# Attention and sorted-expert stages in one block, with fixed slots of 128 sorted rows

## The diff under test

The expert work moves into the attention block, as a fixed number of slots: NSLOT = (3125 + 8 x 127) // 128 = 32. After 20 attention tiles at least SURE = 12 full groups of 128 rows of one expert exist; a first table names them, and their slots are issued among the last two attention tiles' steps and behind them. A second table, made when all rows are counted, names the other 20 slots; a partly filled slot reads 128 rows that end at the expert's last row, and rows not its own get a node number out of bounds. Regions are headed by 128 blank rows, written during attention, in place of the pads. To know the out-degrees by tile 20, the 25 degree slices are worked in the first 21 turns (two a turn in turns 17 to 20). The expert bias comes in by a matmul of three bf16 parts, which GpSimd splits in the first stage. Row buffers number four and results three, in the two gather buffers G and G1. Buffers of the first stages lie over the weight buffers Wd, L1, L2, L3; the second block's expert weights are loaded from slot 12 on. The heavy variants become two skipped blocks behind the light one.

```diff
+SURE_AFTER = 20
...
+        L1 = s3w("L1", [128, NX, KC, C])
+        L2 = s3w("L2", [128, NX, KC, C])
+        L3 = s3w("L3", [128, NX, KC, C])
         weights2 = ExitStack()
         s2w = allocator(weights2)
         Wd = s2w("Wd", [128, NX, KH, C])
-        bdrow = s2w("bdrow", [128, NX, C])
+        bdparts = s2w("bdparts", [65, NX, C], BF16)
...
+                for parts, rest, n in ((b1parts[:, :], b1f, HID),
+                                       (bdparts[:, :, :].rearrange("p e c -> p (e c)"), bdf, NX * C)):
+                    for part in range(3):
+                        at = 32 * part
+                        chain(pool.tensor_copy(hi_part[:, 0:n], rest))
+                        chain(pool.tensor_copy(parts[at:at + 1, :], hi_part[at:at + 1, 0:n]))
+                        if part < 2:
+                            chain(pool.tensor_tensor(rest, rest, hi_part[:, 0:n], ALU.subtract))
...
+        SURE = -(-(SURE_AFTER * PT - NX * 127) // 128)
+        NSLOT = (N + NX * 127) // 128
+        LATE = NSLOT - SURE
+
+        def degree_slices(i):
+
+            if i > SURE_AFTER:
+                return ()
+            return (i, i + NT - SURE_AFTER - 1) if i > 2 * SURE_AFTER - NT + 1 else (i,)
+        slice_no = {part: n for n, part in enumerate(p for i in range(NT) for p in degree_slices(i))}
...
+            dst_rows = [L3f[0:PT, i * WIN // 2:(i + 1) * WIN // 2].bitcast(U16) for i in range(3)]
+            OHT = [L3f[0:PT, i * WIN // 2:(i + 1) * WIN // 2].bitcast(BF16) for i in range(3)]
+            OHs = [w[:, 0:ALL * MW].rearrange("p (j n) -> p j n", n=MW) for w in (L1f, L2f)]
+            rows = [w[:, ALL * MW:ALL * MW + ROW] for w in (L1f, L2f)]
...
+            rbuf = [Gf[1][:, 0:ROW], Gf[1][:, ROW:2 * ROW], Gf[0][:, 0:ROW], Gf[0][:, ROW:2 * ROW]]
+            HTb = [Gf[1][:, 2 * ROW + i * HID:2 * ROW + (i + 1) * HID].rearrange("p (k n) -> p k n", n=128)
+                   for i in range(2)]
+            x2 = [Gf[0][:, 2 * ROW + i * C:2 * ROW + (i + 1) * C] for i in range(3)]
+            hx, rest = [Gf[0][:, 2 * ROW + i * C:2 * ROW + (i + 1) * C] for i in (3, 4)]
...
+                        if 2 <= d < NX + 3:
+                            sp.dma_start(sorted_rows[(d - 2) * REG:(d - 2) * REG + 128, :]
+                                         .rearrange("p (a n) -> p a n", a=3),
+                                         blank.unsqueeze(1).broadcast_to([128, 3, ROW // 3]))\
+                                .then_inc(pf1["blanks_out"], 16)
...
+                    for s in range(NSLOT):
+                        if s == 0:
+                            sp.wait_ge(ex["tab_ready"], 1)
+                            for b in range(2):
+                                sp.wait_ge(sent_row[b], 16 * (SURE_AFTER // 2))
+                            sp.wait_ge(pf1["sums_done"], 3 * (NT - 1))
+                        if s == 2:
+                            sp.wait_ge(pf1["sums_done"], 3 * NT)
+                        if s == SURE:
+                            sp.wait_ge(ex["tab_ready"], 2)
+                            sp.wait_ge(sent_row[0], 16 * ((NT + 1) // 2))
+                            sp.wait_ge(sent_row[1], 16 * (NT // 2))
+                            sp.wait_ge(pf1["blanks_out"], 16 * (NX + 1))
+                        if s >= 4:
+                            sp.wait_ge(ex["turned"], 2 * (s - 4) + 2)
+                            sp.wait_ge(ex["x2_ready"], s - 3)
+                        at = sp.value_load(ttab[0:1, 1, s:s + 1], min_val=0, max_val=NX * REG)
+                        sp.dma_start(rbuf[s % 4], sorted_rows[bass.ds(at, 128), :]).then_inc(rin[s % 4], 16)
+                        if s >= SURE and s - SURE < NX:
+                            e = s - SURE
+                            for tile, w in ((L1, f1_W1), (L2, f1_W2), (L3, f1_Wo)):
+                                sp.dma_start(tile[:, e, :, :], w[e, :, :].rearrange("(k p) n -> p k n", p=128))\
+                                    .then_inc(experts_in, 16)
...
+                def scales(s):
+
+                    pool.wait_ge(ex["ids_ready"], s + 1)
+                    pool.indirect_dma_start(rsg[s % 4][:, :], None, rs_rows,
+                                            bass.IndirectOffsetOnAxis(ids[s % 6][:, :], 0),
+                                            bounds_check=N - 1, oob_is_err=False).then_inc(rs_got[s % 3], 16)
+
+                def results(s):
+
+                    pool.wait_ge(ex["low_ready"], s + 1)
+                    pool.indirect_dma_start(x2_rows, bass.IndirectOffsetOnAxis(ids[s % 6][:, :], 0), x2[s % 3], None,
+                                            bounds_check=N - 1, oob_is_err=False).then_inc(sent[s % 3], 16)
+                    pool.indirect_dma_start(table1, bass.IndirectOffsetOnAxis(ids[s % 6][:, :], 0), hparts[s % 3], None,
+                                            bounds_check=N - 1, oob_is_err=False).then_inc(sent[s % 3], 16)
...
+                    scatter(NT - 3)
+                    pool.wait_ge(ex["rs_sent"], 16)
+                    scales(0)
+                    scales(1)
+                    scatter(NT - 2)
+                    for s in range(NSLOT):
+                        if s + 2 < NSLOT:
+                            scales(s + 2)
+                        results(s)
+                        if s == 3:
+                            scatter(NT - 1)
...
+                def columns2_out(s):
+                    if s >= 2:
+                        act.wait_ge(ex["y_done"], s - 1)
+                    for half in range(2):
+                        act.wait_ge(ex["turned"], 2 * s + half + 1)
+                        act.activation(HTb[s % 2][:, half * (KH // 2):(half + 1) * (KH // 2), :],
+                                       hbanks[half][:, :].rearrange("p (k n) -> p k n", n=128),
+                                       ACT.Copy).then_inc(ex["turned_out"], 1)
+
+                def spread2(s):
+                    act.wait_ge(ex["var_ready"], s + 1)
+                    act.activation(std[:, 1:2], mv[:, 1, 1:2], ACT.Sqrt, bias=eps_ln[:, :]).then_inc(ex["std_ready"], 1)
+
+                def low_part(s):
+                    act.wait_ge(ex["rest_ready"], s + 1)
+                    act.activation(hparts[s % 3][:, C:2 * C], rest, ACT.Copy, scale=LOW).then_inc(ex["low_ready"], 1)
...
+                def turned(s):
+                    pe.wait_ge(rin[s % 4], 16 * (s // 4 + 1))
+                    if s == 0:
+                        pe.wait_ge(pf1["evicted"], STEPS * NT)
+                    for half in range(2):
+                        if s >= 1:
+                            pe.wait_ge(ex["turned_out"], 2 * (s - 1) + half + 1)
+                        for k in range(KH // 2):
+                            at = (half * (KH // 2) + k) * 128
+                            m = pe.transpose(hbanks[half][:, k * 128:(k + 1) * 128], rbuf[s % 4][:, at:at + 128],
+                                             ident[:, :])
+                        m.then_inc(ex["turned"], 1)
+
+                def expert(s):
+                    y = ybanks[s % 2][:, 0:C]
+                    e = pe.value_load(ttab[0:1, 0, s:s + 1], min_val=0, max_val=NX - 1)
+                    if s >= 2:
+                        pe.wait_ge(ex["x2_ready"], s - 1)
+                    if s == 0:
+                        pe.wait_ge(ex["rs_turned"], 1)
+                    pe.matmul(y, ones_b[0:65, :], one(bdparts, e), start=True, stop=False)
+                    for k in range(KH):
+                        if k % (KH // 2) == 0:
+                            pe.wait_ge(ex["turned_out"], 2 * s + k // (KH // 2) + 1)
+                        m = pe.matmul(y, HTb[s % 2][:, k, :], Wd[:, bass.ds(e, 1), k, :].rearrange("p a c -> p (a c)"),
+                                      start=False, stop=(k == KH - 1))
+                    m.then_inc(ex["y_done"], 1)
...
+                    inputs(c - 1)
+                    turned(0)
+                    hidden(c - 1)
+                    pe.wait_ge(weights2_in, 16 * NX)
+                    pe.wait_ge(ex["tab_ready"], 1)
+                    turned(1)
+                    expert(0)
+                    sums(c, 0)
+                    columns(c - 1)
+                    sums(c, 1)
+                    gate(c - 1)
+                    sums(c, 2)
+                    rank(c - 1)
+                    turned(2)
+                    expert(1)
+                    inputs(c)
+                    hidden(c)
+                    turned(3)
+                    expert(2)
+                    columns(c)
+                    turned(4)
+                    expert(3)
+                    gate(c)
+                    turned(5)
+                    expert(4)
+                    rank(c)
+                    for s in range(5, NSLOT):
+                        if s == SURE - 1:
+                            pe.wait_ge(ex["tab_ready"], 2)
+                        if s + 1 < NSLOT:
+                            turned(s + 1)
```

(138 more changed lines are left out.)

653 lines of the change are left out of this document (374 added, 279 removed).

## The program it belongs to

```python
edge_index = jnp.stack([src, dst])
x = x + gat(layernorm(x), edge_index, W, att_src, att_dst, bias)      # 4 heads of 64
# routed feed-forward, on xf = layernorm(x)
H = gelu(xf @ W1 + b1)                                                # 256 -> 1024
probs = softmax(H @ Wg + bg)                                          # 8 experts
assign = argmax(probs)
x = x + where(assign == e, probs[e] * (H @ Wd[e] + bd[e]), 0) over e  # 1024 -> 256
# second block, graph layer (what the expert stage prepares)
h = layernorm(x) * rsqrt(deg_out)
agg = segment_sum(h[src], dst)
x = x + normalize(relu(agg * rsqrt(deg_in) @ W + b))
# then a dense mixture of 8 three-layer experts
```

## The kernel as it stood

| | before |
|---|---|
| time, median of 3 | 1822.84 us |
| profiled execution | 1821.33 us, span 1819.5 us |
| PE (TensorE) busy | 1451.0 us (80%) |
| POOL (GpSimd) busy | 1001.0 us (55%) |
| DVE (VectorE) busy | 863.6 us (47%) |
| ACT (ScalarE) busy | 654.3 us (36%) |
| HBM read, written | 177.81 MB, 36.82 MB |

### One profiled run, no edit

How to read it: one execution, slowest core, us unless ns; L and a number is a source line. 1 busy time by engine, 2 the same in 40 slices (tenths; PEclk the granted TensorE clock), 3 DMA queues, 4 the chain that set the end, 5 groups by cost and what they waited for, 6 DMA issues and landing times. The chain is left out here.

```text
span 1819.5 us, 23305 instructions
## 1 busy us (share of the span) xinstructions
PE 1451.0 (80%) x7144; PEld 1133.9 (62%) x7145; DVE 863.6 (47%) x2259; ACT 654.3 (36%) x1303; POOL 1001.0 (55%) x993
## 2 busy tenths in 40 slices
PE   0992688888888888805777724999999999999997
PEld 0551566666666666504555513887788888888886
DVE  6763566666566666323444442434533434443331
ACT  0221344444444444401111101554544444443442
POOL 3003777777777777112333347767777667666400
PEclk9999988888888888858888875999999999999999
DMA  4014777755555554144443313333333233333200
GB/s 133 29 36 116 210 207 208 209 162 162 163 163 162 162 160 137 53 104 164 150 153 127 119 47 110 105 102 93 104 108 101 86 98 107 91 91 93 61 10 13
DMA packets 109852, 214.23 MB, mean 118 GB/s; under 512 B 34709, under 2 KB 69257, under 8 KB 109584
## 3 DMA queue, kind: packets, MB, share of 16 engines
q0 software_dynamic: 55248, 134.88, 25.6%
q1 hardware_dynamic: 47328, 70.92, 13.0%
q10 hardware_dynamic: 7168, 7.08, 1.2%
HBM read 177.81 MB, written 36.82 MB: 118 GB/s over the span
## 5 line engine op out<-in xcount | busy, mean ns | idle before, releaser
L762 POOL DMA_INDIRECT G<-table,src_all x425 | 410.1, 965 | 145.7 <-issue 125.3
L1878 POOL DMA_INDIRECT Wd<-table,src_all x204 | 224.7, 1101 | 103.7 <-issue 60.1
L1878 POOL DMA_INDIRECT G<-table,src_all x221 | 221.6, 1003 | 78.1 <-issue 72.3
L873 PE MATMUL bank<-G,OH 128*125 128x261 f32 x900 | 215.1, 389 | 9.9 <-DVE G L985 9.9
L1911 ACT ACTIVATE h<-bank,bns 128x250 f32<-128x250 f32 (+1 forms) x240 | 112.8, 521 | 230.7 <-PE bank L2002 230.7
L2002 PE MATMUL bank<-xF,L 128*128 128x250 f32 (+1 forms) x960 | 194.0, 345 | 1.0 <-ACT h L1911 1.0
L873 PEld LDWEIGHTS bank<-G,OH 128*125 128x125 f32 x900 | 167.1, 190 | 43.5 <-DVE G L985 10.2
L2024 PE MATMUL bank<-L,h 128*125 128x256 f32 x800 | 193.2, 380 | 0.0
L2013 PE MATMUL bank<-h,L 128*128 128x250 f32 (+1 forms) x960 | 192.3, 343 | 0.0
L2002 PEld LDWEIGHTS bank<-xF,L 128*128 128x128 f32 x960 | 163.3, 194 | 20.3 <-issue 3.7
L2013 PEld LDWEIGHTS bank<-h,L 128*128 128x128 f32 x960 | 160.0, 192 | 15.1 <-issue 1.7
(11 more groups left out here) (279 smaller groups left out, 2051.8 us busy)
## 6 DMA issues: line engine op xcount, KB each, us to landing
rbuf<-sorted_rows SPq DMA_DIRECT2D x30, 642.0 KB, 4.0
dst_row<-dst SPq DMA_DIRECT2D x25, 531.2 KB
G<-table,src_all POOLq DMA_INDIRECT x646, 2.8
Wd<-in_L_ffn_Wd_dram SPq DMA_DIRECT2D x8, 1024.0 KB, 18.0
sorted_rows<-pads SPq DMA_DIRECT2D x8, 642.0 KB, 8.7
L<-in_L_ffn_W_dram ACTq DMA_DIRECT2D x16, 256.0 KB, 3.1
Wd<-table,src_all POOLq DMA_INDIRECT x204, 2.8
table<-XH SPq DMA_DIRECT2D x25, 127.0 KB
```

The costliest lines, as they stand in the source:

```text
L762: pool.indirect_dma_start(Gs[b][:, j, 0:TW], None, table0, bass.IndirectOffsetOnAxis(src_all[:, d, j:j + 1], 0))\
L873: m = pe.matmul(acc[0:PT, 0:TW + 1], OHs[b][0:rows_of, j, PW:MW], Gs[b][0:rows_of, j, 0:TW + 1], start=(j == 0), stop=(j == ALL - 1))
L1878: pool.indirect_dma_start(rows_of(t, j), None, table1, bass.IndirectOffsetOnAxis(src_all[:, t, j:j + 1], 0))\
```

## Measured

Run time went down by 5.8%.

The changed kernel takes 1718.13 us (median of 4, 1717.38 to 1719.77) against 1823.18 us before: a ratio of 0.9422, 95% interval 0.9408 to 0.9436, 5.8% faster. The profiled execution took 1717.92 us, with a span of 1716.1 us against 1819.5.

A forecast was written before the change was run, and what follows sets the result against it. TensorE's work was to set the slot pace: 774 + 182 - 10 + 22 = 968, then 33 us and 18 us of block changes give 1019 instead of 1098, 79 us less: 1744 us, range 1712 to 1784.

The forecast's parts named there:

- What sets the pace: Expert stage: four row buffers with one slot of look-ahead let TensorE set the pace, at about 5.7 us a slot.
- The size of a slot: Expert slots: TensorE's own work of about 5.7 us each, 32 slots making 182 us.
- Stalls: Expert slots: 16 us from transfers in eight slots that load later weights, some 6 us from the second table.
- The table's term: Expert slots: the second table holds VectorE some 6 us.
- the transfers' term: Eight slots that also load 0.77 MB of later weights: transfers set the pace, about 2 us each, 16 in all.
- The start gap: Before the expert stage: 56 us go, since full slots are known after 20 tiles.
- Interleaving with attention: Attention tail: some 10 us of slot work fall into TensorE's idle time; most interleaved slots lengthen the tail.
- Block changes: Between blocks: 18 us that stood before the experts now stand behind them, after the 33 us already there.
- The first stage: Before attention: GpSimd splits a second bias; a few us are lost there or in attention.
- The strongest way to the other side: Attention: blank writes, third row buffer and doubled slices stretch every turn by 4 us (100 us), for 1845 us.

## Afterwards

### Why the prediction was right, and where it was not

The direction and the range held: 1744 us was forecast, 1712 to 1784, and 1718.13 measured against 1823.18. The main cause of the gain is the order of GpSimd's queue: a slot's out-degree scales are now gathered two slots ahead, where before the gather stood behind the two result scatters of the tile before. With that look-ahead alone taken out of the changed kernel it took 1831.55 us, 0.5% over the kernel before (interval 0.3 to 0.6%), 111 us more than the 1720.19 us that the changed kernel took on the same chip with its row loads held as for two buffers. The look-ahead alone in the kernel before was not run, so what it would give without the merged block is open.

**What sets the pace.** The prediction named waits on two row buffers, on gathered scales and on VectorE's chain, and then laid the recovery to four row buffers and one slot of look-ahead on TensorE. That TensorE would set the pace held: it was busy 116.0 of 128 us (824 to 952). What was said to allow it failed. With two row buffers' worth of loads and the residual copied aside the kernel took 1720.19 us, a ratio of 0.9434 (0.9418 to 0.9449) against 0.9422: no difference. The waits of the kernel before, between 829 and 1065 us, held the answer (engine, operation, what it waited for, total us, times, longest; SPq is the queue of the row loads):

```profile
ACT std L1649 <- DVE mv L1751: 168.8, 28, 6.7
POOL x_rows L1628 <- DVE hparts L1760: 132.0, 28, 12.5
...
PE bank L1672 <- DMA rbuf<-sorted_rows: 67.3, 15, 37.0
...
DVE rstd L1755 <- DMA rsg<-rs_rows,ids_in: 49.1, 27, 2.8
```

```profile
SPq L1606 <- DVEq L1739: 182.1, 28, 8.0
```

VectorE waited for almost every scale, GpSimd for VectorE's scaled result, and the circle of scale gather, scaling, two scatters and the next scale gather takes 7.71 us in one tile and 8.4 on average. Of TensorE's 67.3 us of waiting for row loads 37.0 are the start gap. The other 30.3 fit the same circle: the row loads waited 182.1 us for VectorE to free their buffers, which it does, in its program order, only behind the scaling of the tile before.

**The size of a slot.** Forecast: 5.7 us, the busy time of before by tile. Measured: (120.5 + 35.4 + 9.0) / 32 = 5.15 us busy, bias matmul included, and 4.44 us from slot to slot where nothing waits, since the records of neighbouring matmul groups overlap. With less waiting the clock is higher too: granted 0.97 of full speed between 824 and 952 us, against 0.87 in the expert stage before, and the same matmul records last 390 ns on average against 435, with a median of 379 ns, the duration at 2.4 GHz, in both. The slots ended 206.7 us after the last attention gather, where 234 was forecast: 17 of these 27 us are the busy time (32 x 5.7 against 165), the rest is the overlap of records (0.49 us a slot, 16 us) less what interleaving brought below its forecast. These 27 us are the largest term that was mis-sized.

**Stalls.** Forecast: 16 us by transfers where later weights are loaded, 6 by the second table. Measured: TensorE waited 16.7 us for row loads, but only 8.4 of them between 850 and 885 us, where the later weights are loaded; 4.7 were at the third slot, the rest is spread. It waited 5.9 for VectorE behind the table. The table's term held, the transfers' term was half of its forecast, and that the sum came out is luck.

**The start gap.** That its 56 us would go was forecast rightly, but as the fruit of knowing full slots after 20 tiles. With the experts held until all nodes are counted, and no interleaving, the kernel took 1731.52 us, and TensorE's gap was 14.4 us. Early knowledge is worth these 8.5 us over the same order with the early table (1723.04 us). Interleaving with attention is worth 1 us by the ratios (0.9428 without it, 0.9422 with it) and 7 at most by their intervals, where 10 had been put.

**Block changes.** Forecast: 18 us move behind the experts. Measured: from the last result scatter to the first gather of the second block 5.6 us before, 20.5 after, 14.9 more. So far this held. But the forecast added the 18 us to TensorE's whole gap there, 51 us in all, and TensorE's gap went from 35.4 us only to 40.4. Before, the last result scatter was issued 17.3 us after the last expert matmul ended (1062.52 to 1079.86), now 8.1 us after it (951.94 to 960.08): without the circle the results no longer lag behind. The 10.6 us between 51 and 40.4, with the 27.6 of the slots' end and less the 11.5 by which the last attention gather came later, are 26.7 us, close to the 25.9 by which the forecast of 1744 us was too long.

**The first stage.** Forecast: a few us at most. Measured: 13.3 us, all of them still there at the first gather (160.3 to 173.6 us). With the second bias split left out (and the expert bias with it) the kernel took 1705.52 us, ratio 0.9333 (0.9317 to 0.9349), and the first gather came at 161.0 us, 12.6 earlier. VectorE's operations beside the split lasted 21.0 us with it and 8.0 without. The GpSimd operations themselves wait for nobody and end at 46 us, long before the first slot's bias matmul at 760 us; what they cost is VectorE's time. The Trainium skill, "SBUF — State Buffer", section "SBUF: two separate sides", says that VectorE and GpSimd share one pair of ports as an exclusive lock held for a whole instruction, and that VectorE needs it in its two-port modes, or with two inputs in SBUF against a GpSimd operation that reads SBUF. The trace agrees as far as it goes: a one-input TENSOR_SCALAR (4.10 us for 0.37) and a two-input TENSOR_TENSOR (3.71 for 0.43) end just behind GpSimd's operation, and a TENSOR_REDUCE keeps its 0.42 us. It does not show which ports they used.

**The strongest way to the other side** was a stretch of every attention turn by 4 us. First to last gather took 571.6 us against 573.4: attention did not move.

The gains do not add up one by one. Without the look-ahead of the scales, removing the gap (56 us) is paid back by 14.9 us of block change, 13.3 in the first stage, and by a slower circle: 9.1 us over 32 slots against 8.4 over 30, about 41 us. Of the circle's three parts only the first grew by much: from a gather's issue to the use of its scale 2.85 us before and 3.59 in that kernel, from there to the first scatter 2.61 and 2.66, and from there to the next gather 2.62 and 2.69. The eight turns beside the loads of later weights have 4.7 to 5.3 us in the first part; why the scale comes late there was not isolated. ScalarE's extra step before the scatters is not the reason, as the part that holds it grew by 0.05 us.

### What to carry to other kernels

In a stage where several engines run a tile each, follow one tile's operation back to the same operation of the tile before. A circle through an in-order queue can set the pace whatever the buffers are: here it took 9.1 us a slot although four row buffers and TensorE's look-ahead were in place. A small gather that needs only early data belongs ahead of the scatters that wait for late data, in the same queue.

Before a buffer is blamed, ask which event frees it: two buffers freed by the right event cost nothing here, two freed by the wrong one 220 us. And work that is moved to GpSimd can be charged to VectorE if both run at once, as the 12.6 us of the bias split were here.

### What the runs showed that was not expected

- VectorE stands still beside GpSimd: a TENSOR_SCALAR on 125 x 400 elements took 4.10 us in place of 0.37 and a TENSOR_TENSOR on 128 x 256 took 3.71 in place of 0.43, each ending 0.2 to 0.3 us after a GpSimd TENSOR_TENSOR on 65 x 2048 (4.26 and 4.11 us). A TENSOR_REDUCE beside the second GpSimd operation took its usual 0.42 us. In all, GpSimd's split of the second bias cost 12.6 us up to the first gather.
- The place of one scale gather of 128 values in GpSimd's queue (1.05 us of engine time, 2.2 us to land at least and 2.6 in the median without look-ahead; its use came 4.7 to 5.3 us after issue in the eight turns beside weight loads) is worth 111 us over 32 slots.
- From the last result scatter of one block to the first gather of the next 5.6 us passed where the blocks are neighbours, and 20.5 us where two skipped blocks lie between. That the skipped blocks are the reason was not tried.
